# Longer distances in a relational graph layer: more row slots, more destination matrices, coefficients ten batches ahead

## What was changed

The ring of gathered rows grows from 32 to 48 slots (4 to 6 batches), and the ring of destination matrices from 6 to 20, of which 8 lie in buffer E and 12 in buffer A. Types and one-hot rows get 4 places instead of 2. TensorE makes the coefficients of ten batches ahead of the first tile and keeps that distance. VectorE multiplies them by the edge weights for four batches (32 tiles) in one instruction, and the result lies in SBUF (buffer B) and no longer in PSUM. The mixing of a node tile comes 12 edge tiles behind its last edge tile (4 before), its output 44 behind (8 before). Five semaphores get other names.

```diff
-RING, RGROUPS = 32, 4
-MS = 6
+RING, RGROUPS = 48, 6
+MS, ME = 20, 8
+TS, CU, CAHEAD = 4, 4, 10
...
-        type_hot = arena[:, RING * D:RING * D + 2 * 2 * P].rearrange("p (s k e) -> p s k e", s=2, k=2)
-        type_rows = E[:, 0:2 * 2 * P].bitcast(I32).rearrange("p (s k e) -> p s k e", s=2, k=2)
-        m_ring = E[:, 2 * CB * P:2 * CB * P + MS * WD * BASES].rearrange("p (s d b) -> p s d b", s=MS, b=BASES)
+        type_hot = O.rearrange("p a k f -> p (a k f)")[:, 0:TS * 2 * P].rearrange("p (s k e) -> p s k e", s=TS, k=2)
+        type_rows = E[:, 0:TS * 2 * P].bitcast(I32).rearrange("p (s k e) -> p s k e", s=TS, k=2)
+        m_first = E[:, 2 * CB * P:2 * CB * P + ME * WD * BASES].rearrange("p (s d b) -> p s d b", s=ME, b=BASES)
+        m_rest = A[:, 0:(MS - ME) * WD * BASES].rearrange("p (s d b) -> p s d b", s=MS - ME, b=BASES)
+        made_c = B[:, 0:TILES * BASES].rearrange("p (k b) -> p k b", b=BASES)
...
-            for k, late in (("mix", 4), ("out", 8)):
+            for k, late in (("mix", 12), ("out", 44)):
...
+        def m_slot(k):
+            return m_first[:, k % MS, :, :] if k % MS < ME else m_rest[:, k % MS - ME, :, :]
...
 # SyncE, loads of the edge types
-                    if c >= 2:
-                        sp.wait_ge(sem("type_hot"), 2 * c - 2)
+                    if c >= TS:
+                        sp.wait_ge(sem("type_hot"), 2 * (c - TS) + 2)
...
 # ScalarE
-                    if c >= 2:
-                        act.wait_ge(sem("coef_raw"), c - 1)
+                    if c >= TS:
+                        act.wait_ge(sem("coef_raw"), c - TS + 1)
...
-                one_hot(0)
-                one_hot(1)
+                for c in range(CAHEAD + 2):
+                    one_hot(c)
                 for c in range(BATCHES):
                     for m in range(BLOCKS):
                         if last_tile[m] // CB == c - 1:
                             block_out(m)
-                    if c + 2 < BATCHES:
-                        one_hot(c + 2)
+                    if c + CAHEAD + 2 < BATCHES:
+                        one_hot(c + CAHEAD + 2)
...
 # TensorE
                 def coefficients(c):
                     pe.wait_ge(sem("type_hot"), 2 * c + 2)
-                    if c:
-                        pe.wait_ge(sem("coef_made"), c)
+                    unit, place = c // CU, c % CU
+                    if place == 0 and unit >= 2:
+                        pe.wait_ge(sem("coef_made"), unit - 1)
...
-                coefficients(0)
+                for c in range(CAHEAD):
+                    coefficients(c)
                 for k in range(TILES + 1):
...
-                    if k % CB == 2 and k // CB + 1 < BATCHES:
-                        coefficients(k // CB + 1)
+                    if k % CB == 2 and k // CB + CAHEAD < BATCHES:
+                        coefficients(k // CB + CAHEAD)
...
 # VectorE
-                def coefficients(c):
-                    n = min(CB, TILES - c * CB)
-                    dve.wait_ge(sem("coef_raw"), c + 1)
-                    dve.tensor_tensor(made_c[:, c % 2, 0:n, :], raw.rearrange("p (k b) -> p k b", b=BASES)[:, 0:n, :],
-                                      bc(weight_e[:, c * CB:c * CB + n], BASES), MUL).then_inc(sem("coef_made"), 1)
+                def coefficients(unit):
+                    first, n = unit * CU * CB, min(CU * CB, TILES - unit * CU * CB)
+                    raw = pt[0][:, unit % 2 * 512:unit % 2 * 512 + n * BASES].rearrange("p (k b) -> p k b", b=BASES)
+                    dve.wait_ge(sem("coef_raw"), min((unit + 1) * CU, BATCHES))
+                    dve.tensor_tensor(made_c[:, first:first + n, :], raw, bc(weight_e[:, first:first + n], BASES), MUL
+                                      ).then_inc(sem("coef_made"), 1)
...
                         dve.wait_ge(sem("mixed"), i + 1)
+                        if i:
+                            dve.wait_ge(sem("x2"), i)
...
+                    if k == ME:
+                        dve.wait_ge(sem("table1"), 16)
                     if k >= MS and k % 2 == 0:
                         dve.wait_ge(sem("tile_used"), (k - MS) // 2 + 1)
-                    dve.scalar_tensor_tensor(m_ring[:, k % MS, :, :], bc(iota_h[:, 0:WD], BASES), dst_rel[:, k:k + 1],
-                                             row_bc(made_c[:, c % 2, at, :], WD), ALU.is_equal, MUL
+                    dve.scalar_tensor_tensor(m_slot(k), bc(iota_h[:, 0:WD], BASES), dst_rel[:, k:k + 1],
+                                             row_bc(made_c[:, k, :], WD), ALU.is_equal, MUL
```

More of the change, by code:

```diff
@@ L87, in build @@
         one_branch = {"multiplied": "rel_act", "upper": "rel_dve", "lower": "rel_ps", "y_tiles": "rel_stored0",
-                      "types_in0": "rel_stored1", "types_in1": "rel_w", "type_hot": "h1T", "coef_raw": "h1T_ps",
+                      "types_in0": "rel_stored1", "types_in1": "rel_w", "types_in2": "h2_back", "types_in3": "x_back", "type_hot": "h1T", "coef_raw": "h1T_ps",
                       "coef_made": "scaled", "adj_in0": "hist_ready", "adj_in1": "hist_used", "adj_in2": "hist_zero", "adj_in3": "hist_started",
@@ L92, in build @@
                       "dst_row_in1": "reloaded3", "dst_tiles_in": "dst_heads", "flags_stored": "dst_heads2",
-                      "first_in0": "node_part4", "first_in1": "node_part5", "first_in2": "node_part6",
+                      "first_in0": "node_part6", "first_in1": "gathered3", "first_in2": "seeded",
                       "rest_in0": "gathered0", "rest_in1": "gathered1", "rest_in2": "gathered2",
@@ L201, in build @@
         rows_ring = arena[:, 0:RING * D].rearrange("p (s f) -> p s f", s=RING)
-        type_hot = arena[:, RING * D:RING * D + 2 * 2 * P].rearrange("p (s k e) -> p s k e", s=2, k=2)
-        type_rows = E[:, 0:2 * 2 * P].bitcast(I32).rearrange("p (s k e) -> p s k e", s=2, k=2)
-        m_ring = E[:, 2 * CB * P:2 * CB * P + MS * WD * BASES].rearrange("p (s d b) -> p s d b", s=MS, b=BASES)
-        out_tmp = E[:, 2 * CB * P + MS * WD * BASES:2 * CB * P + MS * WD * BASES + P]
+        type_hot = O.rearrange("p a k f -> p (a k f)")[:, 0:TS * 2 * P].rearrange("p (s k e) -> p s k e", s=TS, k=2)
+        type_rows = E[:, 0:TS * 2 * P].bitcast(I32).rearrange("p (s k e) -> p s k e", s=TS, k=2)
+        m_first = E[:, 2 * CB * P:2 * CB * P + ME * WD * BASES].rearrange("p (s d b) -> p s d b", s=ME, b=BASES)
+        m_rest = A[:, 0:(MS - ME) * WD * BASES].rearrange("p (s d b) -> p s d b", s=MS - ME, b=BASES)
+        out_tmp = E[:, 2 * CB * P + ME * WD * BASES:2 * CB * P + ME * WD * BASES + P]
+        made_c = B[:, 0:TILES * BASES].rearrange("p (k b) -> p k b", b=BASES)
         junk = E[:, 4 * BS * P:4 * BS * P + ET]
@@ L415, in relations @@
                             if n:
-                                sp.dma_start(type_rows[at, c % 2, h, 0:n],
+                                sp.dma_start(type_rows[at, c % TS, h, 0:n],
                                              t["etype"][tile * P:tile * P + n].rearrange("(a e) -> a e", a=1)
-                                             .to_broadcast([RELS, n])).then_inc(sem(f"types_in{c % 2}"), 16)
+                                             .to_broadcast([RELS, n])).then_inc(sem(f"types_in{c % TS}"), 16)
                 sp.wait_ge(sem("flags_stored"), 16 * 5)
@@ L892, in one_hot @@
                 def one_hot(c):
-                    act.wait_ge(sem(f"types_in{c % 2}"), 16 * sum(min(CB, TILES - k * CB) for k in range(c % 2, c + 1, 2)))
-                    if c >= 2:
-                        act.wait_ge(sem("coef_raw"), c - 1)
-                    act.activation(type_hot[:, c % 2, :, :], type_rows[:, c % 2, :, :], ACT.Abs, bias=minus_rel
+                    act.wait_ge(sem(f"types_in{c % TS}"),
+                                16 * sum(min(CB, TILES - k * CB) for k in range(c % TS, c + 1, TS)))
+                    if c >= TS:
+                        act.wait_ge(sem("coef_raw"), c - TS + 1)
+                    act.activation(type_hot[:, c % TS, :, :], type_rows[:, c % TS, :, :], ACT.Abs, bias=minus_rel
                                    ).then_inc(sem("type_hot"), 1)
                     act.wait_ge(sem("type_hot"), 2 * c + 1)
-                    act.activation(type_hot[:, c % 2, :, :], type_hot[:, c % 2, :, :], ACT.Relu, bias=one_col,
+                    act.activation(type_hot[:, c % TS, :, :], type_hot[:, c % TS, :, :], ACT.Relu, bias=one_col,
                                    scale=-1.0).then_inc(sem("type_hot"), 1)
@@ L1184, in relations @@
             def relations():
-                raw = pt[0]
                 def coefficients(c):
                     pe.wait_ge(sem("type_hot"), 2 * c + 2)
-                    if c:
-                        pe.wait_ge(sem("coef_made"), c)
+                    unit, place = c // CU, c % CU
+                    if place == 0 and unit >= 2:
+                        pe.wait_ge(sem("coef_made"), unit - 1)
                     for h in range(2):
```

(28 more changed lines are left out.)

## The computation

```python
def _L1_gnn_ref(h, src, dst, etype, norm, weight, w_comp, bias_param):
    hsrc = h[src]                       # 100000 rows of 128
    coef = w_comp[etype]                # 32 relations, 8 bases
    msg = jnp.zeros((hsrc.shape[0], weight.shape[2]), dtype=h.dtype)
    for b in range(weight.shape[0]):    # 8 bases
        msg = msg + hsrc @ weight[b] * coef[:, b][:, None]
    msg = msg * norm
    node_repr = jax.ops.segment_sum(msg, dst, num_segments=h.shape[0])
    node_repr = node_repr + bias_param
    return jax.nn.relu(node_repr)
...
h = jnp.maximum(_layernorm(x, axis=-1), 0.0)
x = x + _L1_gnn_ref(h, src, dst, edge_type_32, edge_weight1, ...)
```

## Baseline

| what | value |
|---|---|
| median of 3 runs | 5874.68 us (5869.15 to 5880.6) |
| profiled execution | 5876.11 us, span 5874.3 us |
| TensorE busy over the span | 4779.6 us (81%) |
| VectorE busy | 2690.9 us (46%) |
| GpSimd busy | 1516.4 us (26%) |
| layer 1: matmuls of the tiles, L1221, x3116 | 785.7 us |
| layer 1: gathers, L723, x782 | 741.6 us |
| layer 1: matrices of the tiles, L1743, x782 | 527.3 us |
| mean granted TensorE clock | 0.907 |

### Its profile

How to read it: one execution, slowest core, us unless ns; L and a number is a source line. 1 busy time by engine, 2 the same in 40 slices (tenths; PEclk the granted TensorE clock), 3 DMA queues, 4 the chain that set the end, 5 groups by cost and what they waited for, 6 DMA issues and landing times.

```text
span 5874.3 us, 99072 instructions
## 1 busy us (share of the span) xinstructions
PE 4779.6 (81%) x36573; PEld 3995.4 (68%) x36573; DVE 2690.9 (46%) x7772; ACT 1034.8 (18%) x2929; POOL 1516.4 (26%) x1600
## 2 busy tenths in 40 slices
PE   2888758989992665566473999999999999999997
PEld 1555536666662555555332888888888888888887
DVE  5888755555554666666735222222222222222222
ACT  3887621111112000000043000000000000000000
POOL 1000047777772777777300000000000000000000
PEclk8999979999996777677686999999999999999999
DMA  3111132222222333333102444444444444444444
GB/s 118 72 75 76 48 85 67 67 66 67 66 64 55 96 96 96 98 95 97 45 0 82 148 148 148 148 148 147 144 151 146 149 148 149 146 150 145 151 144 148
DMA packets 235594, 629.91 MB, mean 107 GB/s; under 512 B 64193, under 2 KB 129639, under 8 KB 235104
## 3 DMA queue, kind: packets, MB, share of 16 engines
q1 hardware_dynamic: 184688, 520.10, 26.9%
q0 software_dynamic: 50688, 107.11, 6.9%
HBM read 568.80 MB, written 58.59 MB: 107 GB/s over the span
## 4 chain that ended last, share of the span: by engine, by line
PE 47%; DVE 3%; POOL 3%; issue 1%; ACT 1%; DMA 0%; DVEq 0%; POOLq 0%; ACTq 0%
PE ps L1385 26%; PE pt L1385 19%; POOL E L738 3%; PE ps L1354 1%; PE ps L1362 1%; ACT A L855 1%; DVE C L1529 0%; PE pt L1119 0%; DVE E L1529 0%; DVE B L1966 0%; DVE B L1968 0%; DVE B L1965 0%; DVE X L1548 0%; DVE B L1545 0%; DVE B L1967 0%
## 5 line engine op out<-in xcount | busy, mean ns | idle before, releaser
L723 POOL DMA_INDIRECT arena<-table,src_i x782 | 741.6, 948 | 908.3 <-DMA table<-A 670.2
L1221 PE MATMUL ps<-E,arena 128*128 128x288 f32 (+7 forms) x3116 | 785.7, 404 | 97.6 <-DMA arena<-table,src_i 96.4
L1385 PE MATMUL ps<-E,arena 128*128 128x256 f16 x6860 | 761.9, 274 | 108.4 <-DVEq L1995 97.2
L738 POOL DMA_INDIRECT E<-gat_table,src_i x782 | 750.0, 959 | 340.3 <-issue 234.7
L1385 PEld LDWEIGHTS ps<-E,arena 128*128 128x128 fp8e4 x6860 | 674.4, 98 | 191.0 <-issue 109.6
L1385 PE MATMUL ps<-A,arena 128*128 128x256 f16 x6860 | 762.1, 274 | 14.0 <-DVE A L2018 14.0
L1385 PEld LDWEIGHTS ps<-A,arena 128*128 128x128 fp8e4 x6860 | 674.6, 98 | 96.5 <-issue 15.2
L1221 PEld LDWEIGHTS ps<-E,arena 128*128 128x128 f32 x3116 | 503.7, 193 | 317.2 <-issue 145.0
L1385 PE MATMUL pt<-E,arena 128*128 128x256 f16 x5145 | 567.4, 273 | 0.0
L1385 PE MATMUL pt<-A,arena 128*128 128x256 f16 x5145 | 567.4, 273 | 0.0
L1385 PEld LDWEIGHTS pt<-A,arena 128*128 128x128 fp8e4 x5145 | 503.4, 98 | 58.2
(11 more groups left out here) (305 smaller groups left out, 4144.5 us busy)
## 6 DMA issues: line engine op xcount, KB each, us to landing
arena<-adj SPq DMA_DIRECT2D x497, 784.0 KB, 4.3
adj<-E SPq DMA_DIRECT2D x49, 784.0 KB, 3.3
O<-dst_rows SPq DMA_DIRECT2D x112, 224.0 KB, 3.4
arena<-table,src_i POOLq DMA_INDIRECT x782
E<-gat_table,src_i POOLq DMA_INDIRECT x782, 3.7
E<-in_etype SPq DMA_DIRECT2D x781, 16.0 KB
weight_e<-tile_flags SPq DMA_DIRECT2D x216, 32.0 KB
rel_i<-tile_flags SPq DMA_DIRECT2D x216, 32.0 KB
```

The lines of the kernel that those rows point to most:

```text
L723: pool.indirect_dma_start(out=rows_ring[:, k % RING, :], out_offset=None, in_=table, in_offset=bass.IndirectOffsetOnAxis(ap=src_i[:, k:k + ...
L738: pool.indirect_dma_start(out=att_rows[:, b % 3 * AB + at, :], out_offset=None, in_=gat_table, in_offset=bass.IndirectOffsetOnAxis(ap=src_ ...
L1221: mm = pe.matmul(ps[m % 4][:, (lo - WD * m) * BASES:(hi - WD * m) * BASES], rows_ring[:, k % RING, :], m_ring[:, k % MS, lo - first_dst(k) ...
L1385: mm = pe.matmul(banks[u][:, 0:2 * D], adj_ring[:, u, i * P:(i + 1) * P], y[:, i, :], start=(i == 0), stop=(i == NT - 1))
```

## A guess before measuring

The prediction took GpSimd's 782 gathers in layer 1, 1.25 us apart, as the bound. It summed 5874.7 us before, 1 us at the start and 0 at the end to about 5876 us, range 5867 to 5889.

## On the chip

Change in run time: +1.7%.

The changed kernel takes 5974.49 us in the median (5969.63 to 5982.45, 8 runs) against 5873.44 us for the kernel before (also 8 runs): a ratio of 1.0173, 95% interval 1.0162 to 1.0184, so 101 us slower. Its profiled execution took 5977.15 us with a span of 5975.4 us.

What follows compares the result with a forecast made beforehand.

Steps and rivals of the forecast that it cites:

- The bound: Layer 1: GpSimd's 782 gathers, issued 1.25 us apart without rest, set the stage's time.
- the old rings were large enough: Layer 1: a ring of 32 slots is already enough; GpSimd waited only 0.9 us for slots.
- TensorE would wait longer for rows with what it gains: Layer 1: time TensorE saves becomes longer waits for gathered rows, before the change 83.4 us in 60 waits.
- The start and the end: Layer 1: first tile near 841 us, not 805.65, GpSimd waiting 0 to 3 us; at the end about zero.
- That term: Start of layer 1: ten batches of coefficients before the first tile, entered in the sum as 1 us.
- The 782 issues at 1.25 us stay, about 979 us: Layer 1, GpSimd: the gathers keep their number and spacing, so their chain keeps its length of about 979 us.
- a way to slower: Layer 1: matrices built from two SBUF inputs disturb the gathers; no size given, slower in all has chance 0.09.
- the late start: Layer 1: first tile after 841 us costs GpSimd the excess once, 5888 us for 12 more; slower in all 0.09.

## Review

### Why the prediction was wrong

**The main cause.** The change moved the multiplied coefficients from PSUM to SBUF, which gave the instruction that builds a tile's matrix on VectorE a second SBUF input. A GpSimd gather that starts while such an instruction runs, 0.09 us or more behind its start, has to wait for its end: the mean gather rose from 0.948 to 1.080 us, 102.6 us over 782 gathers, and the kernel became 101 us slower where no change was forecast. With that one move made in the kernel before, it became 40 us slower (5907.8 against 5867.4 us); with the whole change kept and the coefficients back in PSUM (the mixing in one bank), it took 5871.9 us, a ratio of 1.0008 with 1 inside the interval; with the coefficients in SBUF and the other input in PSUM, 5875.0 us, likewise the same.

**The bound was read rightly, one consequence of it was not.** The prediction said that GpSimd's rate of issue sets the stage and that the old rings were large enough. With the coefficients in PSUM the larger rings and longer distances gained nothing that can be measured: 782 gathers still took 980.9 us from first start to last (978.7 before). It also said that TensorE would wait longer for rows with what it gains. That does not show: with the coefficients in PSUM these waits between 850 and 1750 us were 61.9 us against 83.4 before, and the 118.9 us of the change come with slower gathers.

**The start and the end.** A first tile about 52 us behind the first gather, instead of 17, was forecast, with a wait of 0 to 3 us of GpSimd; the trace has 52.4 us and 1.69 us for the first wait, and all its waits for slots together 6.9 us against 0.9. That term, put at 1 us in the sum, held in kind and was a few us too small. The two runs without the second SBUF input lie 4.5 us above the kernel before, with 1 just inside both intervals, so its net cost stays open.

**The step that failed** is "The 782 issues at 1.25 us stay, about 979 us". From the first gather to the last it was 1082.7 us, 1.39 us each. The prediction took the duration of a gather for a constant of GpSimd and changed only what surrounds it. It did name matrices with two SBUF inputs as a way to slower, but gave that way no time and, with the late start, a chance of 0.09. The trace of before had the price, at the start of layer 1, where VectorE compares index arrays that all lie in SBUF (start us, us, engine line instruction):

```profile
793.50 1.08 DVE L1762 TENSOR_TENSOR C<-C 112x896 f32<-112x896 int32 x1
793.64 1.77 POOL L723 DMA_INDIRECT arena<-table,src_i  x1 [0.30 <-issue]
...
795.51 1.08 DVE L1765 TENSOR_TENSOR C<-C 112x896 f32<-112x896 int32 x1
795.71 3.06 POOL L723 DMA_INDIRECT arena<-table,src_i  x1 [0.30 <-issue]
796.63 2.03 DVE L1768 TENSOR_SCALAR C<-C 112x3584 f32<-112x3584 f32 x1
```

The first instruction began 0.14 us before the gather at 793.64 and ends at 794.58; the gather ends some 0.82 us later, at 795.41. That is what the whole changed layer shows: a gather that meets such an instruction under way waits for its end and then takes 0.82 us more. The gather of 3.06 us is not the price of that alone. The instruction it met ends at 796.59, but the gather ends at 798.77, 0.11 us behind the end of the TENSOR_SCALAR of 2.03 us, which began meanwhile and has one input; this second wait was not tested. The neighbouring evidence misled: later in the same trace 47 gathers overlap an instruction of 0.29 us with two SBUF inputs (L1732), and only three of them took 1.02 to 1.06 us. An instruction that short leaves little to wait for. The Trainium skill, SBUF — State Buffer, "Who interferes with whom", states that "a DVE instruction with two SBUF inputs contends with a GpSimd instruction that reads SBUF"; the gathers, whose indices lie in SBUF, agree: 0.948 us with one such input, 1.080 with two. The same section reports a probe in which `tensor_tensor` did not stall a DMA, and infers a reason; for these indirect gathers the measurement goes the other way, 1.77 us beside one with both inputs in SBUF.

**Why 101 us and not 40.** The part that the longer distances did play is in the rhythm. Before, VectorE waited once per batch for its coefficients (318.6 us in 97 waits over the layer) and then built eight matrices in a row; where such a row has two SBUF inputs, a gather falls into step with it and loses 0.08 us. In the change VectorE waits for a place every second tile, builds two and pauses. Gathers meet each pair afresh: 213 of them took 1.2 to 1.5 us, and only those go free that start where VectorE rests, within 0.09 us of an instruction's start, or near its end. With the changed kernel's waits made once per eight tiles and nothing else altered, the kernel took 5914.5 us instead of about 5974: of the 101 us, some 57 belong to the pairs, 44 remain. The kernel before with the SBUF coefficients alone, which has bursts of its own, lost 40, with 39 gathers of 1.2 to 1.5 us.

### What to carry to other kernels

Where GpSimd's gathers set the time, look at the operands of every VectorE instruction that runs beside it, and leave one tensor input in PSUM: here moving a small table from PSUM to SBUF cost VectorE 0.01 us per instruction and the gathers more than ten times that. A deeper ring bought nothing where the producer hardly waited for a slot (0.9 us), and it changed the rhythm of a third engine. A price for such contention is found where the same two engines already overlap in the old trace: look at the longest durations of the bounding instruction (3059 ns beside a median of 944), not only at its median, and at what each of them met: here 1.77 us was the price of two SBUF inputs, and 3.06 us had a second cause besides.

### What the runs showed of the hardware

- Who comes first decides. A gather of 0.94 us that finds a matrix instruction of VectorE with two SBUF inputs, one that began 0.09 us or more before it and still runs 0.12 us after the gather's start, ends 0.82 us behind the end of that one instruction: 1.43 us at 1403.52 in the changed kernel, 1.47 us at 1422.01 with VectorE's waits made once per eight tiles. One that starts sooner behind the instruction's start keeps its 0.94 us, as at 1406.50 and 1407.74 in the changed kernel, and it is the instruction that ends a few hundredths of a microsecond later. Between 850 and 1750 us of the three traces whose matrices have two SBUF inputs this gives 2025 of 2027 gathers within 0.06 us. The 0.09 us hold for the matrices: two gathers before the change, at 934.38 and 1473.83, were delayed by an instruction of 0.29 us that began only 0.05 us before them.
- Inside a row of such instructions, back to back, gathers lock to their pace, one every 1.33 us for two instructions of 0.67 us.
- VectorE pays little for it: its matrices took 0.750 and 0.751 us with two SBUF inputs and pairs, 0.745 us in rows of eight, and 0.740 to 0.741 us with one input in PSUM.
- What the gather reads or writes at the point where it waits, and whether a gather whose indices lie elsewhere would be spared, was not tried.
